# Causal mask of one-head diagonal units inside VectorE's maximum, and the split of row maxima on GpSimd

## The chip, the cores and the metric

The kernel runs on one core of one Trainium2 chip. The metric is the device time of one execution in microseconds (us), the median over several runs; lower is better. Engines are called by the names of the profile: PE is TensorE (PEld its weight loads), DVE is VectorE, ACT is ScalarE, POOL is GpSimd, SP issues the transfers.

## What is computed

The input is four sequences of 1024 tokens by 256. Each is normalised and goes two ways. One is a feed-forward block of 704 inner columns with a SiLU, whose output gates the other. The other is grouped-query attention (16 heads of 16, 4 key heads), an output projection and a mixture of 8 experts of which each token takes two:

```
logits = einsum('bqhd,bkhd->bhqk', q, k) * scale
logits = where(tril(ones((l, l))), logits, -inf)
attn = softmax(logits, axis=-1)
ao = einsum('bhqk,bkhd->bqhd', attn, v)
x = x + ao @ w_o           # then the experts, then: out = input + x * gate
```

What matters here is the softmax: it needs, for each query and head, the largest logit among the keys that the query may see (the causal mask takes out the later ones).

## The kernel before, in words

`body(b)` handles one of the four sequences. Its work runs in three stages: the dense block with the projections (`for j in range(CHUNKS * FM)`, twelve steps), attention (`for s in late`), and the experts (`for n in range(N_EX)`). Every engine has an in-order queue; they meet by semaphores, and the order of each queue is written out by the program.

Attention is done in two passes. The first finds row maxima. Its work is cut into units (`smax_units`): 128 queries (`qt`), up to 512 keys (`kn` from `k0`), and as many of the four heads of a key group as fit into 512 columns. For each unit PE multiplies queries by keys into one of two banks of `ps_spare` (L1335); if the unit ends on the diagonal, PE adds for each head a product of the identity with a 128x128 triangle `causal` of -1e30 above the diagonal (L1339). VectorE then reduces the bank to one maximum per query and head (L1038), into `mxa` or, for the second half of the keys, `mxb`. The two banks alternate: PE's unit n waits until VectorE has read unit n-2 (`bank_free`, semaphore `max_used`). A sequence has 152 units. Its units that hold one head and end on the diagonal are 64: 384 or 512 keys wide, one triangle product each, of the 128 triangle products of a sequence.

A group is a key group g with half c of the queries; a sequence has eight. After a group's last unit VectorE joins `mxa` and `mxb` (only for c = 1, L1046) and splits the negated maxima into three bf16 parts by four small chained instructions (L1051, L1052, L1054, L1055) into `mpart`. Four units later PE transposes the parts (`mrow`, L1348), VectorE copies them out (L1063) and a DMA puts them as three rows below the queries (L583); the matching three rows of `ks` hold ones, set once by GpSimd in the first sequence (`ones_below_k`, L696). So the second pass gets logits less their maximum from one product (L1507); ACT takes the exponential (L874), GpSimd zeroes the triangle of diagonal steps (L720), and PE multiplies with the values (L1533).

`attention_plan` writes the order: 41 steps of the first pass lead (`LEAD`), 36 of them beside the dense block's last six steps (`early_steps`), and the others are spread among the score steps by cost. GpSimd's queue holds, in the dense block, the lower halves of the hidden tile (L710), and in attention the triangle zeroing in the order of the plan (L720).

Of the kernel before, what the change touches and what calls it, by code (L numbers as in the profile page):

```python
# [7 lines left out]
P = 128  # L8
F32 = mybir.dt.float32
F32R = mybir.dt.float32r  # L10
BF16 = mybir.dt.bfloat16
# [33 lines left out]
def smax_units(c):  # L45

    units = []
    for qt in range(c * CT, (c + 1) * CT):
        for k0 in range(0, (qt + 1) * P, CH):
            kn = min(CH, (qt + 1) * P - k0)  # L50
            n = min(GH, CH // kn)
            units += [(qt, list(range(j, j + n)), k0, kn) for j in range(0, GH, n)]
    return units

# [123 lines left out]
def build(nc, x, w_q, w_k, w_v, w_o, attn_w, moe_w, gate_w, w1, w3, w2,  # L178
# [20 lines left out]
    with ctx:  # L199
# [32 lines left out]
        causal = sb("causal", [P, P], BF16)  # L232
# [117 lines left out]
        max_used = count("max_used", N_SPARE)  # L350
        mpart_done = count("mpart_done", N_HALF)
# [250 lines left out]
        def _(pool):  # L602
# [35 lines left out]
            for c in range(CHUNKS):  # L638
# [9 lines left out]
            nc.gpsimd.affine_select(out=causal[:, :], in_=causal[:, :], compare_op=ALU.is_ge, fill=NEG, base=0,  # L648
                                    pattern=[[-1, P]], channel_multiplier=1)
# [9 lines left out]
            def body(b):  # L659
# [30 lines left out]

                def ones_below_k():

                    pool.wait_ge(w_lo_done, len(staged))
                    pool.wait_ge(flo_done.sem, flo_done.at(b, TILES))
                    pool.wait_ge(ra_done.sem, ra_done.at(b, TILES))
                    nc.gpsimd.memset(ks[SROWS:SROWS + MROWS, :, :], 1.0).then_inc(ones_done, 1)  # L696
                    pool.wait_ge(ones_done, 1)
# [3 lines left out]
                for j in range(CHUNKS * FM):  # L701
                    for i in (2 * j + 2, 2 * j + 3):
                        if i < TILES:
                            rope(i)
                    if b == 0 and j == TILES:
                        ones_below_k()
                    pool.wait_ge(fhi_done.sem, fhi_done.at(b, j + 1))
                    if j >= 2:
                        pool.wait_ge(fd_ps.sem, fd_ps.at(b, j - 1))
                    nc.gpsimd.tensor_tensor(hd_lo[:, j % 2, :], sgf[:, j % 2, :], hd_hi[:, j % 2, :].bitcast(F32),  # L710
                                            ALU.subtract).then_inc(flo_done.sem, 1)

                for s in late:
                    pool_side([s])
                    if s[0] == "score" and s[3] >= s[2] * CT:
                        for pr in range(2):
                            n = 2 * order[s] + pr
                            wait_apart(pool, exp_done.sem, exp_done.at(b, n + 1))
                            v = pexp[:, n % 4, :, 0:P]
                            nc.gpsimd.affine_select(out=v, in_=v, compare_op=ALU.is_ge, fill=0.0, base=0,  # L720
                                                    pattern=[[0, 2], [1, P]], channel_multiplier=-1)\
                                .then_inc(tri_done.sem, 1)
# [177 lines left out]
        def _(dve):  # L900
# [79 lines left out]
            def body(b):  # L980
# [50 lines left out]
                def spare_step(s):  # L1031
                    if s[0] == "max":
                        _, g, c, u = s
                        qt, heads, k0, kn = units[c][u]
                        j0, nj = heads[0], len(heads)
                        dst = mxa[:, g % 2, j0:j0 + nj, qt] if k0 == 0 else mxb[:, g % 2, j0:j0 + nj, qt - CT]
                        dve.wait_ge(max_ps.sem, max_ps.at(b, spare[s] + 1))
                        last = nc.vector.reduce_max(  # L1038
                            dst, ps_spare[:, bank_of(s), 0:nj * kn].rearrange("p (j n) -> p j n", j=nj), AX_X)
                        last.then_inc(max_used.sem, 1)  # L1040
                        if u == len(units[c]) - 1:

                            dve.wait_ge(max_used.sem, max_used.at(b, spare[s] + 1))
                            ma = mxa[:, g % 2, :, c * CT:(c + 1) * CT]
                            if c:
                                link(nc.vector.tensor_tensor(ma, ma, mxb[:, g % 2, :, :], ALU.max))  # L1046
                            p0, p1, p2 = (mpart[:, g % 2, :, n, :].rearrange("p t j -> p j t") for n in range(3))
                            h = turn_of(g, c)
                            if h >= 2:
                                dve.wait_ge(max_ps.sem, max_ps.at(b, spare[("mrow", *GROUPS[h - 2])] + 1))  # L1050
                            link(nc.vector.tensor_scalar(p0, ma, -1.0, None, ALU.mult))  # L1051
                            link(nc.vector.scalar_tensor_tensor(out=mres[:, :, :], in0=ma, scalar=-1.0, in1=p0,  # L1052
                                                                op0=ALU.mult, op1=ALU.subtract))
                            link(nc.vector.tensor_copy(p1, mres[:, :, :]))  # L1054
                            nc.vector.tensor_tensor(p2, mres[:, :, :], p1, ALU.subtract)\  # L1055
                                .then_inc(mpart_done.sem, 1)
# [209 lines left out]
        def _(pe):  # L1266
# [27 lines left out]
            def body(b, whole):  # L1294
# [28 lines left out]
                def spare_step(s):  # L1323
                    if s[0] == "max":
# [7 lines left out]
                        for n, j in enumerate(heads):  # L1332
                            o = ps_spare[:, bank_of(s), n * kn:(n + 1) * kn]
                            diag = k0 + kn == (qt + 1) * P
# [3 lines left out]
                            if diag:  # L1338
                                ins = nc.tensor.matmul(o[:, kn - P:kn], identb[:, :], causal[:, :], start=False,  # L1339
# [273 lines left out]
DCHAIN_PER = 78  # L1613
PCHAIN_PER = 18
# [36 lines left out]
```

## Time and profile before

| | |
|---|---|
| median of three runs | 1202.29 us (1201.63 to 1205.46) |
| profiled execution | 1198.38 us, of which the span is 1196.7 us |
| PE busy | 1068.8 us (89%) |
| DVE busy | 845.0 us (71%) |
| ACT busy | 582.9 us (49%) |
| POOL busy | 342.5 us (29%) |

The profile is of one execution. Matmuls overlap in the pipeline and their ends are modelled, so PE's busy share is higher than its true load. Idle time of an engine is put down to what ended last before its instruction could start. The chain of waits follows the last instruction back through whatever released each step.

### The profile page before, as it was taken

To read this page: it belongs to the slowest core of one execution; us is meant where nothing else is said; L and a number is where in the kernel's file an instruction comes from. 1 tells how busy PE (TensorE), PEld (TensorE's weight loads), DVE (VectorE), ACT (ScalarE), POOL (GpSimd) and SP (SyncE) were. 2 spreads that over 40 slices of the span, in tenths; PEclk is the share of its full clock that TensorE was granted. 3 is DMA by queue.
4 is the path that set the end of the run, shared out by engine and by line. 5 is a ranking of instruction groups with operands and counts; after the bars stand their busy time and mean duration, and the time that the engine had idled before them with its cause. 6 is when DMAs were issued, how large, how long until landed. Compare 5 with 4: busy or idle time off the path is not lost.

```text
span 1196.7 us, 18872 instructions
## 1 busy us (share of the span) xinstructions
PE 1068.8 (89%) x6848; PEld 645.8 (54%) x6880; DVE 845.0 (71%) x1908; ACT 582.9 (49%) x905; POOL 342.5 (29%) x568
## 2 busy tenths in 40 slices
PE   1588998999988999999998999999999899989997
PEld 1555343368875434337886533335887543433786
DVE  7678888555677888835767888855577688884565
ACT  4452655643353565563335366565335345657342
POOL 5232311122442221123434231212254223112242
PEclk9999999999999999999999999999999999999999
DMA  7174000000129000000025500000011900000002
GB/s 202 56 88 47 1 2 2 18 19 1 60 62 119 2 2 2 2 19 18 18 88 71 64 2 1 2 18 19 1 54 57 123 8 2 2 1 19 19 18 71
DMA packets 49918, 41.31 MB, mean 35 GB/s; under 512 B 9824, under 2 KB 49312, under 8 KB 49824
## 3 DMA queue, kind: packets, MB, share of 16 engines
q1 hardware_dynamic: 49824, 40.08, 18.4%
q8 instruction: 56, 0.92, 0.3%
q14 instruction: 38, 0.31, 0.1%
HBM read 19.74 MB, written 4.19 MB: 20 GB/s over the span
## 4 chain that ended last, share of the span: by engine, by line
PE 66%; DVE 20%; ACT 4%; issue 4%; SPq 3%; DMA 2%; POOL 1%; DVEq 0%; ACTq 0%
PE ps_main L1273 19%; PE ps_acc L1273 11%; PE ps_spare L1335 10%; PE ps_acc L1533 9%; PE ps_main L1507 7%; DVE mxa L1038 6%; PE ps_spare L1273 3%; ACT pexp L874 2%; DVE sgf L1093 2%; DMA qs<-qkT 2%; PE ps_spare L1339 2%; DVE mxb L1038 2%; PE ps_spare L1357 1%; SPq L574 1%; SPq L576 1%
## 5 line engine op out<-in xcount | busy, mean ns | idle before, releaser
L874 ACT ACTIVATE pexp<-ps_main 128x1024 f32<-128x1024 f32 (+3 forms) x384 | 293.0, 809 | 190.9 <-PE ps_main L1507 188.6
L1038 DVE TENSOR_REDUCE mxa<-ps_spare 128x1 f32<-128x512 f32 (+3 forms) x432 | 271.7, 665 | 62.0 <-PE ps_spare L1339 34.6
L1335 PE MATMUL ps_spare<-ks,qs 96*128 96x512 bf16 (+3 forms) x768 | 226.1, 333 | 49.2 <-DVE mxa L1038 33.4
L720 POOL TENSOR_SCALAR_AFFINE_SELECT pexp<-pexp 128x256 f32<-128x256 f32 x256 | 103.5, 409 | 422.0 <-ACT pexp L874 419.7
L1335 PEld LDWEIGHTS ps_spare<-ks,qs 96*128 96x128 bf16 x768 | 73.3, 97 | 228.8 <-DVE mxa L1038 120.3
L1507 PE MATMUL ps_main<-qs,ks 99*128 99x512 bf16 (+3 forms) x768 | 175.5, 327 | 4.2 <-ACT pexp L874 4.0
L1533 PE MATMUL ps_acc<-pexp,vt 128*32 128x512 f32 (+3 forms) x1536 | 164.0, 499 | 0.7 <-POOL pexp L720 0.7
L728 POOL TENSOR_TENSOR gu_lo<-sgm,gu_hi 128x512 fp32r<-128x512 f32 x64 | 82.9, 1296 | 203.7 <-ACT gu_hi L893 203.7
L1038 DVE TENSOR_REDUCE mxb<-ps_spare 128x1 f32<-128x384 f32 (+3 forms) x176 | 109.2, 639 | 28.6 <-PE ps_spare L1339 25.9
L893 ACT ACTIVATE gu_hi<-sgm 128x512 fp32r<-128x512 f32 x64 | 40.4, 632 | 165.8 <-DVE sgm L1254 165.8
L710 POOL TENSOR_TENSOR hd_lo<-sgf,hd_hi 128x512 fp32r<-128x512 f32 x48 | 61.3, 1277 | 138.0 <-ACT hd_hi L826 138.0
L1507 PEld LDWEIGHTS ps_main<-qs,ks 99*128 99x128 bf16 x768 | 63.7, 98 | 68.3 <-ACT pexp L874 33.0
L1339 PE MATMUL ps_spare<-causal,identb 128*128 128x128 bf16 x512 | 100.0, 222 | 0.0
L1273 PE MATMUL ps_acc<-wd_hi,gu_hi 128*128 128x256 f32 x256 | 81.7, 319 | 0.0
L1273 PE MATMUL ps_acc<-wd_lo,gu_hi 128*128 128x256 f32 x256 | 71.5, 279 | 0.0
L1273 PE MATMUL ps_acc<-wd_hi,gu_lo 128*128 128x256 f32 x256 | 71.4, 279 | 0.0
L826 ACT ACTIVATE hd_hi<-sgf 128x512 fp32r<-128x512 f32 x48 | 30.3, 631 | 66.4 <-DVE sgf L1093 66.4
L1250 DVE TENSOR_TENSOR sgm<-ps_main,sgm 128x512 f32<-128x512 f32 x64 | 43.9, 685 | 25.2 <-PE ps_main L1273 16.6
L1533 PEld LDWEIGHTS ps_acc<-pexp,vt 128*32 128x32 f32 x1536 | 31.7, 108 | 48.6 <-issue 35.6
L1339 PEld LDWEIGHTS ps_spare<-causal,identb 128*128 128x128 bf16 x512 | 50.9, 99 | 6.0
L1273 PE MATMUL ps_main<-hmT_hi,wg_hi 128*128 128x512 f32 x128 | 53.7, 419 | 0.0
L1273 PE MATMUL ps_main<-hmT_hi,wu_hi 128*128 128x512 f32 x128 | 53.1, 415 | 0.0
(217 smaller groups left out, 2043.0 us busy)
## 6 DMA issues: line engine op xcount, KB each, us to landing
xr<-in_L_attn_x_dram SPq DMA_DIRECT2D x100, 128.0 KB, 2.1
qs<-qkT SPq DMA_DIRECT2D x96, 128.0 KB, 7.8
out_dram<-x SPq DMA_DIRECT2D x16, 256.0 KB, 2.3
ks<-qkT SPq DMA_DIRECT2D x48, 64.0 KB, 6.5
stage_w<-in_L_attn_w_dram SPq DMA_DIRECT2D x4, 512.0 KB, 6.2
stage_w<-in_L_attn_w_dram SPq DMA_DIRECT2D x1, 1024.0 KB, 5.8
stage_w<-in_L_ffn_gate_w_dram SPq DMA_DIRECT2D x1, 704.0 KB, 7.5
stage_w<-in_L_ffn_up_w_dram SPq DMA_DIRECT2D x1, 704.0 KB, 8.9
```

The costliest lines, as they stand in the source:

```text
L710: nc.gpsimd.tensor_tensor(hd_lo[:, j % 2, :], sgf[:, j % 2, :], hd_hi[:, j % 2, :].bitcast(F32), ALU.subtract).then_inc(flo_done.sem, 1)
L720: nc.gpsimd.affine_select(out=v, in_=v, compare_op=ALU.is_ge, fill=0.0, base=0, pattern=[[0, 2], [1, P]], channel_multiplier=-1)\
L728: nc.gpsimd.tensor_tensor(gu_lo[:, n % 3, :], sgm[:, n % 2, :], gu_hi[:, n % 3, :].bitcast(F32), ALU.subtract).then_inc(mlo_done.sem, 1)
L874: nc.scalar.activation(pexp[:, n % 4, :, 0:w], ps_main[:, 2 * pr:2 * pr + 2, 0:w], ACT.Exp, scale=SCALE).then_inc(exp_done.sem, 1)
L893: nc.scalar.activation(gu_hi[:, n % 3, :], sgm[:, n % 2, :], ACT.Copy).then_inc(mhi_done.sem, 1)
L1038: last = nc.vector.reduce_max(dst, ps_spare[:, bank_of(s), 0:nj * kn].rearrange("p (j n) -> p j n", j=nj), AX_X)
L1250: nc.vector.tensor_tensor(sgm[:, s, :], ps_main[:, 2 + s, :], sgm[:, s, :], ALU.mult)\
L1273: ins = nc.tensor.matmul(out_ap, a_sel(a[x], k), b_sel(bb[y], k), start=first and n == 0, stop=last and n == len(todo) - 1, skip_group_che ...
L1335: ins = nc.tensor.matmul(o, qs[0:SROWS, c, g * GH + j, (qt - c * CT) * P:(qt - c * CT + 1) * P], ks[0:SROWS, g, k0:k0 + kn], start=True, s ...
L1339: ins = nc.tensor.matmul(o[:, kn - P:kn], identb[:, :], causal[:, :], start=False, stop=True, skip_group_check=True)
L1507: ins = nc.tensor.matmul(ps_main[:, 2 * pr + j, 0:w], ks[0:SROWS + MROWS, g, kt * P:(kt + 1) * P], qs[0:SROWS + MROWS, c, g * GH + 2 * pr ...
L1533: ins = nc.tensor.matmul(ps_acc[j * VW:(j + 1) * VW, h % 2, q0:CH], vt[:, kt, g, :], pexp[:, (2 * n + j // 2) % 4, j % 2, 0:CH - q0], star ...
```

## The change

The 64 units of a sequence that hold one head and end on the diagonal lose their triangle product on PE. VectorE handles such a unit by one call of `tensor_tensor_reduce` that adds to the bank's columns, in place, the last `kn` columns of a mask that is now 512 columns wide, and takes the maximum of the sums, starting from the lowest float32. The other units stay as they were. The split of a group's maxima moves from VectorE to GpSimd as four instructions on the maxima themselves, not negated; the three rows of `ks` become -1 in place of 1. For c = 1 VectorE still joins `mxa` and `mxb` and now signals `ma_done`. VectorE's first unit of a group waits until the split of the group two before is done.

```diff
+LOWEST = -3.4028234663852886e38
+def masked_on_vector(unit):
+    qt, heads, k0, kn = unit
+    return len(heads) == 1 and k0 + kn == (qt + 1) * P
-        causal = sb("causal", [P, P], BF16)
+        causal = sb("causal", [P, CH], BF16)
...
 # GpSimd
-            nc.gpsimd.affine_select(out=causal[:, :], in_=causal[:, :], compare_op=ALU.is_ge, fill=NEG, base=0,
-                                    pattern=[[-1, P]], channel_multiplier=1)
+            nc.gpsimd.affine_select(out=causal[:, :], in_=causal[:, :], compare_op=ALU.is_ge, fill=NEG,
+                                    base=CH - P, pattern=[[-1, CH]], channel_multiplier=1)
+                def max_parts(s):
+                    if s[0] != "max" or s[3] != len(units[s[2]]) - 1:
+                        return
+                    _, g, c, _ = s
+                    h = turn_of(g, c)
+                    ma = mxa[:, g % 2, :, c * CT:(c + 1) * CT]
+                    p0, p1, p2 = (mpart[:, g % 2, :, n, :].rearrange("p t j -> p j t") for n in range(3))
+                    if c:
+                        wait_apart(pool, ma_done.sem, ma_done.at(b, g + 1))
+                    else:
+                        wait_apart(pool, max_used.sem, max_used.at(b, spare[s] + 1))
+                    if h >= 2:
+                        wait_apart(pool, max_ps.sem, max_ps.at(b, spare[("mrow", *GROUPS[h - 2])] + 1))
+                    link(nc.gpsimd.tensor_copy(p0, ma))
+                    link(nc.gpsimd.tensor_tensor(mres[:, :, :], ma, p0, ALU.subtract))
+                    link(nc.gpsimd.tensor_copy(p1, mres[:, :, :]))
+                    nc.gpsimd.tensor_tensor(p2, mres[:, :, :], p1, ALU.subtract).then_inc(mpart_done.sem, 1)
                 def ones_below_k():
...
+                    if ready:
+                        pool.wait_ge(mpart_done.sem, mpart_done.at(b, ready))
-                    nc.gpsimd.memset(ks[SROWS:SROWS + MROWS, :, :], 1.0).then_inc(ones_done, 1)
+                    nc.gpsimd.memset(ks[SROWS:SROWS + MROWS, :, :], -1.0).then_inc(ones_done, 1)
...
+                    for s in early[j][0] + early[j][1]:
+                        max_parts(s)
                 for s in late:
+                    max_parts(s)
                     pool_side([s])
 # VectorE
+                        if u == 0 and turn_of(g, c) >= 2:
+                            dve.wait_ge(mpart_done.sem, mpart_done.at(b, turn_of(g, c) - 1))
-                        last = nc.vector.reduce_max(
-                            dst, ps_spare[:, bank_of(s), 0:nj * kn].rearrange("p (j n) -> p j n", j=nj), AX_X)
+                        if masked_on_vector(units[c][u]):
+                            o = ps_spare[:, bank_of(s), 0:kn]
+                            last = nc.vector.tensor_tensor_reduce(o, o, causal[:, CH - kn:CH], 1.0, LOWEST,
+                                                                  ALU.add, ALU.max, dst)
+                        else:
+                            last = nc.vector.reduce_max(
+                                dst, ps_spare[:, bank_of(s), 0:nj * kn].rearrange("p (j n) -> p j n", j=nj), AX_X)
                         last.then_inc(max_used.sem, 1)
-                        if u == len(units[c]) - 1:
+                        if c and u == len(units[c]) - 1:
                             dve.wait_ge(max_used.sem, max_used.at(b, spare[s] + 1))
                             ma = mxa[:, g % 2, :, c * CT:(c + 1) * CT]
-                            if c:
-                                link(nc.vector.tensor_tensor(ma, ma, mxb[:, g % 2, :, :], ALU.max))
-                            link(nc.vector.tensor_scalar(p0, ma, -1.0, None, ALU.mult))
-                            link(nc.vector.scalar_tensor_tensor(out=mres[:, :, :], in0=ma, scalar=-1.0, in1=p0,
-                                                                op0=ALU.mult, op1=ALU.subtract))
-                            link(nc.vector.tensor_copy(p1, mres[:, :, :]))
-                            nc.vector.tensor_tensor(p2, mres[:, :, :], p1, ALU.subtract)\
-                                .then_inc(mpart_done.sem, 1)
+                            nc.vector.tensor_tensor(ma, ma, mxb[:, g % 2, :, :], ALU.max).then_inc(ma_done.sem, 1)
 # PE
-                            diag = k0 + kn == (qt + 1) * P
+                            diag = k0 + kn == (qt + 1) * P and not masked_on_vector(units[c][u])
-                                ins = nc.tensor.matmul(o[:, kn - P:kn], identb[:, :], causal[:, :], start=False,
+                                ins = nc.tensor.matmul(o[:, kn - P:kn], identb[:, :], causal[:, CH - P:CH], start=False,
```

## Rows read from the trace of the kernel before

**Rows 1.** The page, first line: the span.
```profile
span 1196.7 us, 18872 instructions
```

**Rows 2.** Windows: setup, maxima beside the dense block, attention; PE to POOL busy (instructions), PEclk, DMA.
```profile
30.00:40.00 10.00, 0.00 (x0) 0.00 (x0) 7.44 (x11) 4.37 (x5) 0.00 (x0) 1.00 0.52 163
...
367.00:404.00 37.00, 33.36 (x205) 20.68 (x206) 29.88 (x60) 11.38 (x19) 8.00 (x7) 1.00 0.63 71
404.00:521.00 117.00, 108.64 (x788) 44.03 (x786) 91.20 (x195) 69.26 (x96) 24.23 (x60) 0.99 0.02 6
```

**Rows 3.** Chain, by line: window 367:404, then window 404:521.
```profile
by line: PE ps_main L1273 28.8%; DVE mxa L1038 18.8%; PE ps_spare L1335 16.3%; DMA qs<-qkT 15.6%; DVE sgf L1093 12.2%; PE ps_acc L1273 11.0%; PE ps_spare L1339 6.3%; ACT pexp L874 2.8%; issue 2.0%; PE ps_main L1507 1.2%; PE ps_spare L1348 1
...
by line: PE ps_acc L1533 22.2%; PE ps_spare L1335 20.1%; PE ps_main L1507 15.3%; DVE mxa L1038 9.3%; DVE mxb L1038 5.1%; ACT pexp L874 4.5%; PE ps_acc L1273 3.7%; PE ps_spare L1339 3.0%; PE ps_spare L1357 2.7%; issue 2.5%; DVE mpart L1055 1
```

**Rows 4.** Waits of PE, 404:521: total us, times, longest.
```profile
PE ps_spare L1335 <- DVE mxa L1038: 5.1, 10, 1.3
```

**Rows 5.** Chain in order of time, 171 to 190: start us, us, what.
```profile
172.36 0.46 DVE mpart L1051
...
173.30 0.23 DVE mpart L1055
173.53 1.17 DVE mxa L1038 x2
...
176.50 0.06 PE ps_spare L1339
```

**Rows 6.** VectorE's groups, shapes apart: busy us, mean ns, idle before.
```profile
L1038 DVE TENSOR_REDUCE mxa<-ps_spare 128x1 f32<-128x512 f32 x320 | 207.6, 684 | 29.3 <-PE ps_spare L1335 25.0 <-PE ps_spare L1339 2.7
...
L1250 DVE TENSOR_TENSOR sgm<-ps_main,sgm 128x512 f32<-128x512 f32 x64 | 43.9, 685 | 25.2 <-PE ps_main L1273 16.6 <-ACT sgm L888 8.6
...
L1093 DVE SCALAR_TENSOR_TENSOR sgf<-ps_main,scale_u,sgf 128x512 f32<-128x512 f32 x48 | 35.9, 748 | 8.2 <-ACT sgf L817 4.4 <-PE ps_main L1273 2.0
...
L1038 DVE TENSOR_REDUCE mxb<-ps_spare 128x1 f32<-128x384 f32 x64 | 34.5, 554 | 10.9 <-PE ps_spare L1339 9.3
...
L1022 DVE TENSOR_TENSOR rr<-ps_spare,qkT 128x384 f32<-128x384 f32 x32 | 17.7, 553 | 21.4 <-ACT qkT L783 21.4
...
L1055 DVE TENSOR_TENSOR mpart<-mres,mpart 128x16 bf16<-128x16 f32 x32 | 10.0, 312 | 1.1
L1054 DVE CAST mpart<-mres 128x16 bf16<-128x16 f32 x32 | 9.7, 303 | 1.1
...
L1051 DVE TENSOR_SCALAR mpart<-mxa 128x16 bf16<-128x16 f32 x32 | 7.5, 234 | 1.1
L1052 DVE SCALAR_TENSOR_TENSOR mres<-mxa,mpart 128x16 f32<-128x16 f32 x32 | 7.1, 223 | 1.1
...
L973 DVE TENSOR_REDUCE low_max<-low_max 128x1 f32<-128x3 f32 x1 | 0.2, 156 | 0.0
```

**Rows 7.** Timeline of VectorE, body 1: start us, us, engine, line, what.
```profile
375.61 1.92 DVE L1038 TENSOR_REDUCE mxa<-ps_spare 128x1 f32<-128x512 f32 x3
```

**Rows 8.** GpSimd's groups, shapes apart.
```profile
L674 POOL TENSOR_TENSOR ra<-qk,cos_t 128x64 f32<-128x64 f32 x32 | 11.1, 345 | 0.0
...
L651 POOL TENSOR_SCALAR_AFFINE_SELECT pick<-pick 128x1024 bf16<-128x1024 bf16 x3 | 4.6, 1534 | 0.3
...
L632 POOL TENSOR_TENSOR ptmp<-rstd 128x4 f32<-128x4 f32 x10 | 2.7, 266 | 0.0
```

**Rows 9.** Timeline of GpSimd, then VectorE, 87.6 to 94 (body 0).
```profile
89.87 3.51 POOL L696 MEMSET ks<- 3x4096 bf16 x1
...
90.08 3.36 DVE L1054 CAST mpart<-mres 128x16 bf16<-128x16 f32 x1
```

**Rows 10.** Timeline, 509.5 to 512.3: the last group's maxima (body 1).
```profile
510.62 0.18 DVE L1046 TENSOR_TENSOR mxa<-mxa,mxb 128x16 f32<-128x16 f32 x1
...
510.93 0.41 POOL L720 TENSOR_SCALAR_AFFINE_SELECT pexp<-pexp 128x256 f32<-128x256 f32 x1 [1.74 <-ACT pexp L874]
...
512.17 0.33 PE L1348 MATMUL ps_spare<-identb,mpart 128*12 128x128 bf16 x3 [0.40 <-DVE mpart L1055]
```

More of the change, by code:

```diff
@@ L350, in build @@
         max_used = count("max_used", N_SPARE)
+        ma_done = count("ma_done", NKV)
         mpart_done = count("mpart_done", N_HALF)
@@ L694, in ones_below_k @@
                     pool.wait_ge(flo_done.sem, flo_done.at(b, TILES))
+                    ready = sum(s[0] == "max" and s[3] == len(units[s[2]]) - 1 for j in range(TILES)
+                                for s in early[j][0] + early[j][1])
+                    if ready:
+                        pool.wait_ge(mpart_done.sem, mpart_done.at(b, ready))
                     pool.wait_ge(ra_done.sem, ra_done.at(b, TILES))
-                    nc.gpsimd.memset(ks[SROWS:SROWS + MROWS, :, :], 1.0).then_inc(ones_done, 1)
+                    nc.gpsimd.memset(ks[SROWS:SROWS + MROWS, :, :], -1.0).then_inc(ones_done, 1)
                     pool.wait_ge(ones_done, 1)
@@ L1040, in spare_step @@
                         last.then_inc(max_used.sem, 1)
-                        if u == len(units[c]) - 1:
+                        if c and u == len(units[c]) - 1:
                             dve.wait_ge(max_used.sem, max_used.at(b, spare[s] + 1))
                             ma = mxa[:, g % 2, :, c * CT:(c + 1) * CT]
-                            if c:
-                                link(nc.vector.tensor_tensor(ma, ma, mxb[:, g % 2, :, :], ALU.max))
[L1047 to L1050, printed above, removed]
-                            link(nc.vector.tensor_scalar(p0, ma, -1.0, None, ALU.mult))
-                            link(nc.vector.scalar_tensor_tensor(out=mres[:, :, :], in0=ma, scalar=-1.0, in1=p0,
-                                                                op0=ALU.mult, op1=ALU.subtract))
-                            link(nc.vector.tensor_copy(p1, mres[:, :, :]))
-                            nc.vector.tensor_tensor(p2, mres[:, :, :], p1, ALU.subtract)\
-                                .then_inc(mpart_done.sem, 1)
@@ L1610, in _ @@
                     body(b, True)
-DCHAIN_PER = 78
-PCHAIN_PER = 18
+DCHAIN_PER = 50
+PCHAIN_PER = 42
 _INS = ['L0_attn_x', 'L0_attn_w_q', 'L0_attn_w_k', 'L0_attn_w_v', 'L0_attn_w_o', 'L0_attn_attn_norm_w',
```

## The prediction

> **What bounds the kernel now.** I read the page's first line, then busy times by stage, then the chain of waits by stage, then PE's waits, then single groups and stretches of the timeline. The span is 1196.7 us [rows 1]; the profiled execution, 1198.4, is 3.9 below the median of the runs, so I sum against 1198.4 and add 3.9 at the end. The four sequences repeat, and I read the second one.
>
> The windows show where the change acts: in 37 us in which the leading maxima run beside the dense block, and in the 117 us of attention. In both, DVE is busy for about 80% (29.9 of 37.0, 91.2 of 117.0) and PE for over 90% [rows 2]. The experts' stage is not touched. Neither engine has much room, and the chain says how they share the path. Beside the dense block the maxima hold 18.8% of the chain and the triangle products 6.3%; in attention the maxima hold 9.3% and 5.1%, the triangle products 3.0%, and PE's three other large lines 57.6% together [rows 3]. So PE sets most of attention, and DVE sets stretches of it. PE's true idle time before a unit, ended by a maximum, is 5.1 us in attention, in ten places of up to 1.3 us [rows 4]. That is what a quicker DVE can give back as long as PE's own work stays.
>
> **The change part by part.**
>
> *Triangle products.* A product on the chain takes 0.06 us, start to start [rows 5], though its row lasts longer, since products overlap. Of the 128 in a sequence 64 go. All on the path, they are worth 64 x 0.06 = 3.8 us a sequence; all in the shade of DVE, nothing. The chain says in between: 6.3% of 37 is 2.3 us for the 58 products that belong to the lead, of which 26 go: 1.05. In attention 3.0% of 117 is 3.5 us for 70, of which 38 go: 1.9. Together -3.0 a sequence.
>
> *The masked maximum.* A maximum over 512 columns takes 0.684 us, one over 384 takes 0.554. No row shows an instruction that adds, writes back to the bank and keeps a maximum. The nearest with two inputs, one of them in PSUM, take 0.685 at 512 and 0.553 at 384, as long as the plain maximum; with a third operand 0.748 at 512; and the smallest instruction that writes one number per partition takes 0.156 [rows 6]. So the lower bound of the extra price is 0 (no row with two inputs is shorter by more than a nanosecond, so I see no gain), and the upper one is 0.064 + 0.156 = 0.22, if the result leaves by an instruction of its own at full length. Three plain maxima in a row take 1.92, where three times 0.684 is 2.05: neighbours overlap by 0.06 [rows 7]. I take 0.156 - 0.06 = 0.10. On DVE's whole load that is 64 x 0.10 = 6.4 a sequence. On the path by the chain: 7.0 us of maxima in the lead (18.8% of 37) and 16.8 in attention (14.4% of 117) are 11 and 26 units at 0.64; of the lead's 38 units 26 are masked, of attention's 114 it is 38, so about 7.5 and 8.7 of them: 16 x 0.10 = +1.6 a sequence. The bounds are 0 and 16 x 0.22 = 3.5, or 14 if DVE came to set every unit.
>
> The Trainium skill, VectorE: DVE Perf Modes, section Two Vector instructions with no wait between them, says that an operation which also writes out its accumulator is two instructions. No run so far shows it; the same page, section The TRN2 errata, puts the fixed part of an instruction at about 150 cycles of 0.96 GHz. An estimate by that page is 0.156 us more per masked unit, and the sum of this part would be +2.5 in place of +1.6. It speaks against the change, and as a mechanism it is the slower rival below.
>
> *The split leaves DVE.* Four instructions of 0.312, 0.303, 0.234 and 0.223 [rows 6] are 1.07 us a group, 8.6 a sequence. On the chain they stand as one lump from 172.36 to 173.53 [rows 5], during which no bank comes free. In attention five groups are split: 5.4 us, and L1055 has between 1 and 2% of the chain there [rows 3], 1.2 to 2.3 us, where its five rows would have 5 x 0.312 = 1.6: they are mostly on the path. In the lead they don't appear in the chain's line; I count them at nothing there. When the lump goes, PE's own queue is late next. I take half: -2.7 a sequence, with bounds of 0 and -5.4; PE's 5.1 us of idle time [rows 4] is about as much.
>
> *One lump in the first sequence.* GpSimd's memset of the three rows of `ks` (3.51 us) ran beside DVE's L1054, which took 3.36 us [rows 9] in place of (9.7 - 3.36) / 31 = 0.20 as a rule [rows 6]. After the change the copies that sit before that memset are GpSimd's own, so DVE runs on. This gives 3.36 - 0.20 = 3.2 once, less what the memset now delays behind it in GpSimd's queue (the next lower half, L710), for which I take 0.7: -2.5, bounds 0 and -3.2.
>
> *The split on GpSimd.* The nearest rows are 0.266 for 4 columns and 0.345 for 64 [rows 8]; for 16 I take 0.28, so a group needs 4 x 0.28 = 1.12, and with gaps as in DVE's lump, which stands as 1.17 on the chain [rows 5], about 1.2. (The Trainium skill, GPSIMD Engine Reference, section 3.1, has a two-input operation at 1.96 times VectorE's time for 2048 elements; by it a group would need 2.1. These rows are for few columns and decide.) Behind it wait the triangle zeroings of attention (L720), and PE's value products wait for these. In the dense block GpSimd's next instruction is L710 of the next step, microseconds later; I cost it at nothing there. In attention the last group is the tightest: the join starts at 510.62, a zeroing at 510.93, and PE waits 0.40 for the last part, until 512.17 [rows 10]. There the parts would end about as late as now, and the zeroing come after them. I take +0.8 a sequence over the five groups; bounds 0 and 5 x 1.2 = 6.0.
>
> *The rest.* DVE's new wait before a group's first unit is for a split finished a whole group earlier; behind it stand the units, but it is over long before. The wider mask costs GpSimd two setup instructions, at most as long as the 1.53 us select on 1024 columns [rows 8], before it waits for the weights; GpSimd is idle all through 30 to 40 [rows 2], which hides them.
>
> *The sum.* By the chain: -3.0 + 1.6 - 2.7 + 0.8 = -3.3 a sequence, -13.2 for four, and -2.5: -15.7. By loads: PE loses 3.8 and DVE 8.6 - 6.4 = 2.2 a sequence, and whichever sets the end gets between these, less 0.8: -1.4 to -3.0, with the lump of the first sequence -8 to -14.5. I take -13: 1198.4 - 13 = 1185.4, and with 3.9 it is 1189.
>
> **The rivals.**
>
> *The masked maximum is dear (slower).* The place is DVE in all 64 units; the mechanism is a separate read-out at full length plus a slower in-place pass over the bank. At 0.22 DVE's load grows by 64 x 0.22 - 8.6 = 5.5 a sequence, at 0.30 by 10.6. Half of it on the path, with the triangle products worth half (-1.5) because PE waits more, and +0.8 for GpSimd: +2.0 or +4.6 a sequence, less 2.5 once: 1208 or 1218. It decides from about 0.2. For it: no row shows the operation, and every row with a third operand is longer. Against: two-input rows cost no more than a maximum.
>
> *GpSimd's queue takes the gain.* If the split holds up a zeroing in most groups, or PE waits for the transposed parts, some 3 of the 6.0 us a sequence come back: about 1200. For it: the row at 510.93 stands just where the parts would run. Against: PE transposes the other groups' parts four units later.
>
> *The lumps were worth more.* If all 5.4 come back: -3.0 + 1.6 - 5.4 = -6.8 a sequence, -27, and -3.2: 1172. Against it: PE is busy for 93% of attention.
>
> *The change moves nothing that counts.* The triangle products hide behind DVE and the lumps are refilled: 1202.
>
> **How the numbers follow.** Forecast 0.50 (1181 to 1197 by itself), dear maximum 0.20, GpSimd's queue 0.13, more than forecast 0.12, nothing 0.05. A measurement of this kernel can tell about 0.3%, 3.6 us, from no change: faster is below 1198.7, same up to 1205.9. Faster: 0.50 + 0.12 + half of GpSimd's case = 0.68; slower: nearly all of the dear maximum, 0.19; same 0.13. The range from 1177 to 1210 leaves out half of the large gain and the dearer half of the slower case.
>
> **What would show it.** The triangle row (L1339) falls to 256. A VectorE group of 256 stands in the place of plain maxima, in all forms with its read-out not over 0.79 at 512 and 0.66 at 384; over 0.2 more each, the prediction is wrong on the slow side. The four rows of the split stand on POOL at 0.2 to 0.35, and no long copy beside the memset. PE's idle time ended by a maximum falls below 5.1 in an attention window; a wait of PE on POOL in the transposes over 0.5 us a group, or of the value products, would show GpSimd's case.

## The result, and the profile after

The changed kernel takes 1175.45 us, median of four runs (1174.66 to 1175.91), beside 1202.44 (1201.63 to 1205.46) for the kernel before: a ratio of 0.977 (0.9753 to 0.9788), 27.0 us less. The forecast was 1189, with a range from 1177: the gain is twice the size that I forecast. It lies near the 1172 of the rival "The lumps were worth more".

The profiled execution took 1175.91, 22.5 less than that of before, which lay 3.9 below its median. Page of after, its first lines; PE, DVE and POOL answer to the table of before:

```profile
span 1174.2 us, 18673 instructions
...
PE 1051.0 (90%) x6624; PEld 631.6 (54%) x6624; DVE 824.9 (70%) x2036; ACT 582.7 (50%) x905; POOL 373.5 (32%) x696
```

I cut each sequence at four events: its first maximum, its first exponential, its last maximum and its last exponential. This gives three stages (lead, attention, tail). Times in us, for sequences one to four, read off the timelines of ACT and VectorE:

| stage | before | after | change, all four |
|---|---|---|---|
| lead | 38.45, 35.40, 35.43, 36.55 | 35.02, 35.00, 35.02, 35.02 | -5.8 |
| attention | 106.33, 106.82, 106.32, 106.31 | 101.92 four times | -18.1 |
| tail | 21.80 each | 21.87 each | +0.3 |
| rest of the program | 537.8 | 538.9 | +1.1 |

So the gain is in attention, 4.5 us a sequence, and in the lead of the first sequence, 3.4. The rest of the program, which the change hardly touches, lies anywhere from 535 to 541 in the profiles of this study. Most of that is in the stretch up to the first maximum of all (80.4 us before, 82.1 after, up to 84.6 elsewhere). What sets it I have not found, and a difference of 4 us in a total is therefore not read as an effect.

Two entries of before are out of line: the second attention and the fourth lead. In both, and in no other stage of the table, the granted clock of PE fell for a few us from 1.00 to 0.50, the lower of its two levels (1.2 GHz). Beside an undisturbed attention of before, 106.32, after is 4.4 shorter.

Windows of after, sequence two, with the columns of [rows 2]: the lead beside the dense block, then attention as cut above. The second fence has the same cut of before, and its third sequence, which the clock left undisturbed (the third number from the end).

```profile
361.00:398.00 37.00, 32.05 (x180) 19.95 (x180) 28.93 (x74) 11.80 (x19) 11.12 (x19) 1.00 0.70 72
397.58:499.50 101.92, 96.06 (x683) 38.56 (x682) 87.09 (x212) 61.90 (x84) 25.40 (x70) 1.00 0.01 2
```

```profile
403.77:510.59 106.82, 99.69 (x722) 41.54 (x720) 88.97 (x189) 61.96 (x84) 21.84 (x54) 0.98 0.01 2
689.20:795.52 106.32, 98.37 (x722) 40.91 (x720) 89.09 (x189) 61.95 (x84) 21.81 (x54) 1.00 0.01 2
```

VectorE's busy time in attention fell by only 1.9 us, since the masked maxima have an additional row each. Yet attention is 4.4 to 4.9 shorter. The busy times do not say what changed; the waits do. Waits of PE and of its weight loads (PEld) in the same stretch of after, then of before for the loads (PE's row of before is [rows 4]):

```profile
PE ps_spare L1366 <- DVE mxa L1081: 2.1, 6, 0.6
...
PEld ps_spare L1366 <- DVE mxa L1081: 17.5, 39, 0.9
```

```profile
PEld ps_spare L1335 <- DVE mxa L1038: 22.4, 44, 1.6
```

In this row PE waits for a bank 6 times and at most 0.6 us, where it was 10 times and up to 1.3; with the other rows that wait for a maximum before a unit it is 3.8 us, where it was 5.8. The waits that went are the long ones, as long as a lump of the split (1.17 on the chain [rows 5]). In the chain of after no split of VectorE stands, and one group's split on GpSimd does (1.24 us from 402.47). The maxima of both kinds hold 11.7 + 6.8 + 1.8 = 20.3% of attention:

```profile
by line: PE ps_acc L1564 19.7%; PE ps_spare L1366 18.3%; PE ps_main L1538 13.3%; DVE mxa L1081 11.7%; DVE ps_spare L1078 6.8%; issue 4.5%; ACT pexp L910 3.5%; PE ps_spare L1388 3.1%; PE ps_acc L1304 2.8%; DVE mxb L1081 1.8%; DVE hm L1219 1.
```

The groups of after, shapes apart, that answer to [rows 6 and 8]: plain and masked maxima with the read-out (DVE), the split (POOL), the triangle products that remain (PE).

```profile
L1081 DVE TENSOR_REDUCE mxa<-ps_spare 128x1 f32<-128x512 f32 x256 | 166.9, 685 | 28.5 <-PE ps_spare L1366 27.0
L1078 DVE CUSTOM_DVE_ANT_0 ps_spare<-ps_spare,causal 128x512 f32<-128x512 f32 x128 | 86.8, 714 | 3.9 <-PE ps_spare L1366 2.9
L1078 DVE CUSTOM_DVE_ANT_0 ps_spare<-ps_spare,causal 128x384 f32<-128x384 f32 x128 | 70.7, 569 | 18.0 <-PE ps_spare L1366 17.5
...
L1078 DVE DVE_READ_ACCUMULATOR2_ANT mxa<- 128x1 f32 x128 | 18.2, 142 | 0.0
...
L718 POOL TENSOR_TENSOR mpart<-mres,mpart 128x16 bf16<-128x16 f32 x32 | 8.6, 269 | 2.6
L717 POOL CAST mpart<-mres 128x16 bf16<-128x16 f32 x32 | 8.2, 255 | 2.1
L715 POOL CAST mpart<-mxa 128x16 bf16<-128x16 f32 x32 | 8.1, 254 | 21.5 <-DVE mxa L1087 17.0 <-DVE mxa L1078 4.3
L716 POOL TENSOR_TENSOR mres<-mxa,mpart 128x16 f32<-128x16 f32 x32 | 7.4, 232 | 2.7
...
L1370 PE MATMUL ps_spare<-causal,identb 128*128 128x128 bf16 x256 | 42.4, 220 | 0.0
```

By the rows a masked maximum costs 0.714 + 0.142 = 0.86 at 512 columns and 0.71 at 384. That is not its price, as the timeline shows. VectorE of after, sequence two; then GpSimd and VectorE about the memset in the first:

```profile
369.60 0.69 DVE L1078 CUSTOM_DVE_ANT_0 ps_spare<-ps_spare,causal 128x512 f32<-128x512 f32 x1
370.20 0.14 DVE L1078 DVE_READ_ACCUMULATOR2_ANT mxa<- 128x1 f32 x1
370.20 0.73 DVE L1078 CUSTOM_DVE_ANT_0 ps_spare<-ps_spare,causal 128x512 f32<-128x512 f32 x1
370.85 0.14 DVE L1078 DVE_READ_ACCUMULATOR2_ANT mxa<- 128x1 f32 x1
370.85 0.73 DVE L1078 CUSTOM_DVE_ANT_0 ps_spare<-ps_spare,causal 128x512 f32<-128x512 f32 x1
...
91.21 0.26 POOL L715 CAST mpart<-mxa 128x16 bf16<-128x16 f32 x1
91.55 0.23 POOL L716 TENSOR_TENSOR mres<-mxa,mpart 128x16 f32<-128x16 f32 x1
91.84 0.26 POOL L717 CAST mpart<-mres 128x16 bf16<-128x16 f32 x1
92.18 0.27 POOL L718 TENSOR_TENSOR mpart<-mres,mpart 128x16 bf16<-128x16 f32 x1
92.66 3.51 POOL L729 MEMSET ks<- 3x4096 bf16 x1 [0.21 <-POOL mpart L718]
...
93.03 1.29 DVE L1081 TENSOR_REDUCE mxa<-ps_spare 128x2 f32<-128x512 f32 x2 [1.11 <-PE ps_spare L1370]
94.36 0.75 DVE L1124 SCALAR_TENSOR_TENSOR sgf<-ps_main,scale_u,sgf 128x512 f32<-128x512 f32 x1
```

The read-out starts together with the next masked maximum, at 370.20 and 370.85. From start to start a masked maximum takes 0.65. Three plain ones in a row take 1.92 [rows 7], so (1.92 - 0.684) / 2 = 0.62 from start to start: a price of 0.03. Over all places in this trace where two such maxima of 512 columns follow without a pause, the mean is 0.627 for the masked (56 places) and 0.613 for the plain (120), a price of 0.014. It lies between 0.01 and 0.03. The split takes 1.24 from 91.21 to the end of its last part on GpSimd, and during the memset VectorE's maxima run at their usual length.

### The profile page after: what moved, and what is told of

Its sections match the earlier page's. It is cut to its first block, busy times and chain, and to the rows that moved or that the text cites. A ratio compares the mean times of both kernels' runs of the same rounds, so it can differ in the third digit from the quotient of the medians.

```text
span 1174.2 us, 18673 instructions
## 1 busy us (share of the span) xinstructions
PE 1051.0 (90%) x6624; PEld 631.6 (54%) x6624; DVE 824.9 (70%) x2036; ACT 582.7 (50%) x905; POOL 373.5 (32%) x696
## 4 chain that ended last, share of the span: by engine, by line
PE 60%; DVE 22%; issue 5%; ACT 5%; DMA 3%; SPq 3%; POOL 2%; DVEq 0%; ACTq 0%
PE ps_main L1304 18%; PE ps_acc L1304 10%; PE ps_acc L1564 8%; PE ps_spare L1366 8%; PE ps_main L1538 6%; DVE ps_spare L1078 5%; DVE mxa L1081 5%; PE ps_spare L1304 3%; ACT pexp L910 3%; DMA qs<-qkT 2%; DVE sgf L1124 2%; PE ps_spare L1388 1%; SPq L584 1%; PE ps_spare L1598 1%; SPq L586 1%
## 5 line engine op out<-in xcount | busy, mean ns | idle before, releaser
L1366 PE MATMUL ps_spare<-ks,qs 96*128 96x512 bf16 (+3 forms) x768 | 223.9, 331 | 41.1 <-DVE mxa L1081 12.0
L1081 DVE TENSOR_REDUCE mxa<-ps_spare 128x1 f32<-128x512 f32 (+2 forms) x304 | 198.6, 686 | 56.1 <-PE ps_spare L1370 27.2
L1366 PEld LDWEIGHTS ps_spare<-ks,qs 96*128 96x128 bf16 x768 | 70.8, 97 | 221.1 <-DVE mxa L1081 77.0
L1078 DVE CUSTOM_DVE_ANT_0 ps_spare<-ps_spare,causal 128x384 f32<-128x384 f32 (+1 forms) x256 | 156.3, 641 | 22.0 <-PE ps_spare L1366 20.5
L684 POOL TENSOR_TENSOR ra<-qk,cos_t 128x256 f32<-128x256 f32 x64 | 34.4, 563 | 60.7 <-ACT vt L813 39.4
L853 ACT ACTIVATE sgf<-ps_main,scale_g 128x512 f32<-128x512 f32 x48 | 32.9, 684 | 41.1 <-PE ps_main L1304 41.1
```

The source lines that it names most:

```text
L1078: last = nc.vector.tensor_tensor_reduce(o, o, causal[:, CH - kn:CH], 1.0, LOWEST, ALU.add, ALU.max, dst)
L1081: last = nc.vector.reduce_max(dst, ps_spare[:, bank_of(s), 0:nj * kn].rearrange("p (j n) -> p j n", j=nj), AX_X)
L1366: ins = nc.tensor.matmul(o, qs[0:SROWS, c, g * GH + j, (qt - c * CT) * P:(qt - c * CT + 1) * P], ks[0:SROWS, g, k0:k0 + kn], start=True, s ...
```

## The experiments

Three theories were put up. **Lumps**: four chained small instructions on VectorE keep both banks from coming free, and nearly all of their time was on the path; the masked maximum costs 0.03 to 0.05. **Triangles**: most of the gain is the 256 products that PE no longer does. **Dear read-out**: the masked maximum costs its rows, 0.16 to 0.17 a unit, and hides a still larger gain. In the expectations they are L, T and D. All ratios are to the kernel before, run beside each experiment; its medians there are 1200.8 to 1201.4, up to 1.6 below the 1202.4 that stands beside after. A difference to after, in us of the medians, is therefore good to about 2 us; the stages of a profile agree from sequence to sequence much better, mostly to 0.1 us where the granted clock stayed at 1.00.

**The mask alone.** Before, with the masked maximum in place of the 256 products; the split stays on VectorE.

```
-diag = k0 + kn == (qt + 1) * P
+diag = k0 + kn == (qt + 1) * P and not masked_on_vector(units[c][u])
...
+if masked_on_vector(units[c][u]):
+    last = nc.vector.tensor_tensor_reduce(o, o, causal[:, CH - kn:CH], 1.0, LOWEST, ALU.add, ALU.max, dst)
```

> The kernel before with the mask moved alone: the 64 one-head diagonal units of a sequence are masked in VectorE's maximum and lose their triangle product; the split of the maxima stays on VectorE. Theory L (the lumps of the split on VectorE were nearly all on the path, and the masked maximum costs only 0.03 to 0.05 us from start to start): the triangle products give some 12 us and the masked maxima take back 3 to 9, so 3 to 9 us faster than before, ratio 0.992 to 0.998. Rival T (PE's queue sets attention, and the triangle products are the gain): 14 to 18 us faster, ratio about 0.987.

1193.31 us (1192.83 to 1196.06), ratio 0.9939 (0.9915 to 0.9963): 8.1 less. Attention is 105.38 in three of the four sequences (before: 106.3) and 106.93 in the third, in which the granted clock fell to 0.50 for a few us.

**The split alone.** Before, with the split on GpSimd; PE keeps all triangles, VectorE its plain maxima. Against after:

```
-diag = k0 + kn == (qt + 1) * P and not masked_on_vector(units[c][u])
+diag = k0 + kn == (qt + 1) * P
...
-if masked_on_vector(units[c][u]): ... tensor_tensor_reduce ...
+last = nc.vector.reduce_max(...)
```

> The kernel before with the split moved alone: the row maxima are split on GpSimd, all triangle products stay on PE and all maxima are plain. Theory L: 17 to 23 us faster than before (5.4 us of split a sequence in attention and 3 once), ratio about 0.984. Rival T: 3 to 8 us, ratio about 0.995.

1180.91 us (1180.64 to 1181.72), ratio 0.9835 (0.9808 to 0.9862): 20.5 less, three quarters of the whole. Its attention takes 102.48 in all four sequences, 3.84 less than an undisturbed one of before; its first lead takes 35.42 in place of 38.45, the later ones 35.40 as before. Window and PE's wait, second sequence:

```profile
399.79:502.27 102.48, 97.83 (x722) 40.87 (x720) 85.39 (x173) 61.95 (x84) 25.23 (x70) 1.00 0.01 2
```

```profile
PE ps_spare L1361 <- DVE mxa L1076: 2.2, 6, 0.7
```

The two parts add up to 28.6, the whole change is 27.0: they are nearly independent.

**No mask.** After, with plain maxima in the 64 units; these units leave the causal mask out.

```
-if masked_on_vector(units[c][u]): ... tensor_tensor_reduce ...
+last = nc.vector.reduce_max(...)
```

> The changed kernel with plain maxima in the 64 units, so that the mask is left out there altogether (neither PE nor VectorE applies it). It takes the price of the masked maximum alone away. Theory L (0.03 to 0.05 us a unit, about half of it on the path): 4 to 8 us faster than the changed kernel, about 1169, ratio to before 0.972. Rival D (the read-out of 0.14 us counts in full): 256 x 0.16, half on the path, 20 us faster, about 1155, ratio 0.961.

1171.17 us (1170.23 to 1171.58), ratio 0.975 (0.9723 to 0.9776): 4.3 below after. By the stages it is 0.65 in each attention and 0.5 in each lead, 4.6 together. So all 256 masked maxima together cost about 4 us on the path, and the dear read-out is out: at 0.16 a unit VectorE would carry 41 us more, and half of that on the path would be 20.

**Triangles back.** After, with the 256 products on PE again; the masked maximum stays, so the mask is added twice in these units.

```
-diag = k0 + kn == (qt + 1) * P and not masked_on_vector(units[c][u])
+diag = k0 + kn == (qt + 1) * P
```

> The changed kernel with the 256 triangle products issued on PE again beside the mask on VectorE (the mask is then added twice). It puts back PE's part alone. Theory L: 6 to 10 us slower than the changed kernel, about 1183, ratio to before 0.984. Rival T: 14 to 18 us slower, about 1191, ratio 0.991.

1183.21 us (1182.72 to 1184.65), ratio 0.9856 (0.9829 to 0.9883): 7.8 above after; by the stages 1.2 in each attention and 0.9 in each lead, 8.3 together. The products are worth about 8 of the 27.0, so the triangles are not the gain's main part.

**Memset late.** Before, with GpSimd's memset behind the first split, so that the two no longer run side by side.

```
+pool.wait_ge(mpart_done.sem, mpart_done.at(b, 1))
...
 nc.gpsimd.memset(ks[SROWS:SROWS + MROWS, :, :], 1.0)
```

> The kernel before with one wait more: GpSimd's single memset of the three rows of ks starts only when the first split is done, so that it no longer runs beside VectorE's copy of 3.36 us. All theories: that copy falls to 0.2 and the lead of the first sequence from 38.4 to 35.4, 3 us faster than before, ratio 0.9975. Rival (the memset then delays GpSimd's lower half and PE): under 1 us.

1197.09 us (1194.12 to 1201.28), ratio 0.996 (0.9946 to 0.9974): 3.7 less. The first lead is 35.42 (38.45 before), 3.0 less: the one row of 3.36 us [rows 9] was on the path at nearly its full length. The attention of this profile took 108.11 in three sequences and 106.32 in one, though nothing in it was changed. The windows of sequences three and four show the difference: in each of the three long ones the granted clock fell to 0.50 twice, in the fourth not at all.

```profile
690.35:798.46 108.11, 101.17 (x722) 41.95 (x720) 88.97 (x189) 61.98 (x84) 21.91 (x54) 0.97 0.01 2
977.96:1084.28 106.32, 98.35 (x722) 40.90 (x720) 89.10 (x189) 61.96 (x84) 21.89 (x54) 1.00 0.01 2
```

**The lump back.** After, with four chained instructions of the old shapes put back on VectorE at each group's end, into scratch that nobody reads. GpSimd's split stays.

```
+link(nc.vector.tensor_scalar(p0, ma, -1.0, None, ALU.mult))
...
+link(nc.vector.scalar_tensor_tensor(out=dres[:, :, :], in0=ma, scalar=-1.0, in1=p0,
+                                    op0=ALU.mult, op1=ALU.subtract))
...
+link(nc.vector.tensor_copy(p1, dres[:, :, :]))
...
+link(nc.vector.tensor_tensor(p2, dres[:, :, :], p1, ALU.subtract))
```

> The changed kernel with four chained small instructions put back on VectorE at each group's end, on scratch, as the split was; the split itself stays on GpSimd. If the split's 1.07 us a group on VectorE are the gain, 17 us slower than the changed kernel (about 1192, ratio to before 0.992), all of it in attention: first exponential to last maximum 106 a sequence in place of 101.9, the lead as it is. If the gain of the split came from elsewhere (GpSimd finishing the parts earlier for PE's transposes), under 5 us.

1189.84 us (1188.32 to 1191.54), ratio 0.991 (0.9886 to 0.9934): 14.4 above after. Attention is 105.67 in the first two sequences (101.92 in after) and 105.86 and 106.07 in the others; the leads, in which three lumps stand as well, are the 35.0 of after. Windows, then waits, of its second sequence:

```profile
399.98:505.65 105.67, 96.59 (x683) 38.60 (x682) 90.47 (x228) 61.90 (x84) 25.31 (x70) 1.00 0.01 2
```

```profile
PE ps_spare L1391 <- DVE mxa L1099: 5.4, 11, 1.3
...
PEld ps_spare L1391 <- DVE mxa L1099: 21.6, 41, 1.6
```

PE's waits are those of before again (5.1 in ten places, up to 1.3 [rows 4]), without any split on VectorE that PE or GpSimd needs. So it is neither the parts' lateness nor GpSimd: it is VectorE's time at that place. Four lumps lie between the first exponential and the last maximum (the fifth that the prediction counted comes behind the last maximum). They take 0.92, 0.92, 1.00 and 0.91, which is 3.75 together, and attention is 3.75 longer: in attention a lump costs its whole length. It stands whole in the chain, here from 428.21:

```profile
428.21 0.20 DVE dpart L1076
...
428.43 0.19 DVE dres L1078
...
428.64 0.23 DVE dpart L1081
...
428.90 0.24 DVE dpart L1083
```

The third and fourth attention show a second cost. Behind one lump in each the granted clock fell, after PE had stood waiting; here the lump starts at 763.58:

```profile
763.50:768.20 4.70, 3.11 (x28) 1.00 (x27) 4.45 (x16) 2.08 (x4) 1.69 (x6) 1.00 0.01 2
768.20:771.60 3.40, 3.40 (x26) 1.65 (x22) 1.84 (x4) 1.12 (x3) 2.87 (x8) 0.50 0.01 4
```

In the four profiles with such lumps (before, the mask alone, the memset late, this one) the clock fell in 7 of the 16 attentions, each time within 5 us behind a lump, and that made an attention 0.2 to 1.8 us longer. In the five with 41 leading steps and no lump in attention (after, the split alone, no mask, triangles back, the spread in attention) it fell in none of 20. (In the run below that spreads the lump everywhere it fell in one, from the end of the lead on.)

**The lump spread, everywhere and in attention alone.** Is it VectorE's load, or its lying in one piece? The same four instructions, one behind each of the next four maxima; first for all groups, then only for those that end in attention, with the lump kept in the lead.

```
-if False and lump:
+if True and lump:                      # behind each maximum
     lump_step()
...
-while lump and (not False or turn_of(g, c) == N_HALF - 1):     # at the group's end
+while lump and (not True or turn_of(g, c) == N_HALF - 1):      # everywhere
+while lump and (s not in late or turn_of(g, c) == N_HALF - 1): # in attention alone
     lump_step()
```

> As the run with the four instructions put back, but one behind each of the next four maxima (all four at once only for the last group). Theory Load (in attention any microsecond on VectorE is on the path): as slow as the lump, about 1190 to 1192. Theory Lump (it counts because no bank comes free for 1.07 us on end): at least half of it goes, 1180 to 1184.

> The changed kernel with the four instructions put back on VectorE's scratch: in a lump for the three groups that end beside the dense block, spread behind the next four maxima for the groups of attention. Load and place of the lead are those of the run with lumps. Theory Lump: attention 103.6 a sequence as in the spread run and lead 35.0, so about 7 us slower than the changed kernel, half of what the lumps cost. Theory Load: 105 and more, as slow as with lumps, 15 us.

Everywhere: 1190.44 us (1189.21 to 1191.51), ratio 0.9909 (0.9886 to 0.9931), as much as the lump itself, which missed what the lump theory expected. Its profile says why. Attention is 103.6, but the lead is 40.66 in the first sequence and 36.61 to 37.43 in the others (35.0 in after and with the lump). In the first lead a copy, now later, again ran beside the memset (VectorE's timeline), and behind it, from 96.6 on, the granted clock was 0.50 for 6.8 us:

```profile
94.05 1.68 DVE L1081 CAST dpart<-dres 128x16 bf16<-128x16 f32 x1
```

Why the other leads grew by 1.6 and more I can only argue (the clock fell at the end of the fourth alone): VectorE's queue serves the dense block there, too, and each small instruction stands before one of its passes.

In attention alone: 1179.06 us (1177.77 to 1182.54), ratio 0.9828 (0.9797 to 0.9859): 3.6 above after, where the lump cost 14.4. Its leads are 34.99, its attention 103.61:

```profile
397.38:500.99 103.61, 96.56 (x683) 38.38 (x682) 90.28 (x228) 62.01 (x84) 25.42 (x70) 1.00 0.01 2
```

```profile
PE ps_spare L1391 <- DVE mxa L1099: 2.8, 7, 0.9
...
PEld ps_spare L1391 <- DVE mxa L1099: 20.2, 43, 1.2
```

VectorE does the same instructions (228) and is as busy as with the lump (90.28, 90.47), and attention is 2.1 us shorter. Of the lump's 3.75, 1.7 are its load, and 2.1 come of its lying in one piece.

**The lead's length.** With less on VectorE the number of leading steps might have another best value. One constant was changed: `LEAD = 41` to 37, 43, 45 and 49.

> The changed kernel with 37 leading steps in place of 41, so four maxima move from before the first score into attention. If VectorE's load sets attention, ACT's first exponential starts some 2 us earlier and the last maximum ends as before: within 3 us of the changed kernel. If the units before the first score stand on the path by themselves, up to 8 us faster, about 1168.

> The changed kernel with 43 leading steps in place of 41: two maxima more before the first score. With 37 steps the lead was 0.3 us a sequence shorter and attention at least 2.4 longer. If VectorE's load goes on setting attention: lead +0.3 to +1.3, attention -1.2, so between 3 us faster and even. If the 41 steps sit at a turning point: slower by 2 us or more.

> The same with 45 leading steps: lead +0.6 to +2.6 a sequence, attention -2.4 if VectorE's load sets it: between 6 us faster and 1 us slower. If 41 is a turning point: slower by 4 us or more.

> The same with 49 leading steps: eight maxima more before the first score, while ACT has nothing to do. Lead +2 to +5 a sequence, attention -4.8 at most: between 8 us faster and 8 us slower; if ACT's and PE's scores then become the bound of attention, slower.

| LEAD | us (range) | ratio to before | lead, attention, summed over four |
|---|---|---|---|
| 37 | 1189.55 (1186.66 to 1190.43) | 0.9895 (0.9872 to 0.9919) | 138.7, 421.9 |
| 41 (after) | 1175.45 (1174.66 to 1175.91) | 0.977 (0.9753 to 0.9788) | 140.0, 407.7 |
| 43 | 1175.89 (1173.58 to 1180.09) | 0.9807 (0.9776 to 0.9838) | 144.2, 403.3 |
| 45 | 1189.46 (1186.13 to 1196.66) | 0.9918 (0.9891 to 0.9945) | 149.3, 409.8 |
| 49 | 1199.77 (1196.12 to 1203.2) | 0.999 (0.9972 to 1.0008) | 163.0, 408.2 |

At 43 the lead gives away what attention gains (547.8 and 547.6 for both stages together); 37, 45 and 49 are slower by 14 us and more, outside the ranges that the theory of VectorE's load gave. Nothing better than after was found. Part of this is the granted clock: it fell to 0.50 in two attentions at 37 (107.07 and 105.85, beside 104.65 and 104.33), in all four at 45 and 49, and in none at 41 and 43. How 45 and 49 would do without that no run shows. At 49 PE itself runs out of work at the lead's end (windows, columns as before; the granted clock is the third number from the end):

```profile
403.00:406.00 3.00, 1.76 (x10) 0.61 (x8) 2.96 (x8) 2.21 (x4) 0.00 (x0) 1.00 0.01 3
406.00:409.00 3.00, 2.29 (x5) 0.40 (x4) 3.00 (x11) 0.00 (x0) 0.00 (x0) 0.61 0.01 4
409.00:412.00 3.00, 2.87 (x7) 0.99 (x8) 2.31 (x5) 0.79 (x1) 1.00 (x4) 0.50 0.01 3
412.00:416.00 4.00, 4.00 (x20) 1.72 (x17) 2.04 (x4) 2.38 (x4) 1.23 (x3) 0.50 0.03 7
```

VectorE is busy throughout from 403 to 409 while PE is busy for 4.05 of these 6 us. Then the granted clock falls to 0.50, the lower of its two levels (1.2 GHz), and a product of 512 columns (L1366) takes 0.61 us by its row, where it takes 0.39 from 420 on, at 1.00.

## Why the prediction was wrong

**The split leaves DVE: the step that failed.** It read: "When the lump goes, PE's own queue is late next. I take half: -2.7 a sequence, with bounds of 0 and -5.4". The split alone shortened an attention by 3.84, with GpSimd's side already in it, and the lump put back lengthened it by 3.75. The forecast for both sides was -2.7 + 0.8 = -1.9. Nor was the 5.4 right: only four of the five groups end before the last maximum, and a lump's rows are 0.97 without the one long copy, which the mean of 0.303 holds. The four lumps of before take 1.18, 1.08, 1.18 and 1.12 on the timeline, 4.6 together. So at least 84% of a lump's time in before, and all of it in the lump put back, was on the path, not half. Two things in the rows should have told me. The lump stands whole on the chain, at 1.17 with no other work in it [rows 5]. And PE's longest wait, 1.3 [rows 4], is as long as a lump: while VectorE splits, one bank waits to be read and the other one, too, and PE has no third. PE being busy for 93% of attention did not speak against that; its few pauses were these. When the lump went PE's wait in its own row fell from 5.1 to 2.1, and its queue did not refill the gap. That VectorE also waited at a split, for PE's transposes of two groups earlier, is not the cause: the lump put back has no such wait and costs as much.

**The sum by loads pulled it further.** I chose -13 between the chain's -15.7 and the loads' -8 to -14.5. Busy time knows no lumps: the spread and the lump have the same load and differ by 2.1 us a sequence in attention. With 15.4 in attention for the split and 3.0 for the first lead, and my own -5.6 for the mask, the sum would have been -24.0, beside 22.5 between the two profiles.

**From 22.5 to 27.0: what the sum left out.** I summed against the profiled execution and added 3.9 for the median. But the four runs of after lie within 1.3 us, and its profiled one is the slowest of them: the 3.9 did not come back. The runs of before spread from 1196.9 to 1205.5. Of the 41 that stand beside the experiments, the 16 with a mean granted clock of at most 0.990 have a median of 1202.7, the 8 with 0.994 or more one of 1199.5; after's four have 0.997 or 0.998. So some of the 27.0 may be that the clock falls less often once the lumps are gone; no run here separates that, and it stays open. That the total came near the rival's 1172 is partly luck: that rival had all of 5.4 come back and nothing from the clock.

**GpSimd: +0.8 forecast, at most 0.7 measured.** The group takes 1.24 (about 1.2 forecast), its rows 0.23 to 0.27 (0.2 to 0.35 forecast). PE waits for it in the transposes (L1379) four times in the whole program, 1.4 us together: that is the tight last group of each sequence [rows 10], and no dearer than before, when VectorE made the parts (1.6). The value products wait 0.8 us for GpSimd's zeroings, 0.7 before. If the lumps of before were on the path whole, 4.6 less 3.84 is what GpSimd's side takes back in an attention; if they were not, it takes less. Before a split GpSimd stands idle 21.5 us in all, waiting for VectorE; it had room.

**One lump in the first sequence: right.** -2.5 forecast, 3.0 to 3.4 in the leads, and 3.7 in the total of the memset moved alone. I took 0.7 for the memset's delay of GpSimd's queue; nothing of it shows.

**In the lead: nothing, right.** The later leads fell from 35.4 to 35.0 (the fourth, with its fall of the clock, from 36.55). The split has no part in that: with the split alone they stay at 35.40, and with the lump put back at 35.0. There the same lumps cost nothing.

**Triangles and masked maximum: right in sum.** The two together were put at -5.6; measured alone -8.1, and 5.5 from the split alone to after. Each was overrated: the products are worth 7.8 (12 forecast), the mask costs 4.3 (6.4 forecast). I had taken 0.10 a unit; the timeline shows 0.01 to 0.03. My limit of 0.79 and 0.66 for the rows with the read-out was passed (0.86 and 0.71), though not the 0.2 more (0.88 and 0.75) that was to show the slow side. The sign was badly chosen, since rows overlap. The Trainium skill, VectorE: DVE Perf Modes, section Two Vector instructions with no wait between them, says that an operation that writes out its accumulator is two instructions. This trace agrees: the read-out has a row of its own, 142 ns. But the additional 0.156 that I worked out from that page's fixed part is not what a unit costs; the read-out starts with the next unit, and the measurement decides.

**The other signs.** The triangle products fell to 256, no long copy stands beside the memset, and PE's idle time fell: these held.

## What to carry to other kernels

When two engines share a ring of two buffers, look for the places where the second engine does anything other than empty buffers: in attention, with PE busy for over 90%, such a piece cost its whole length, and the granted clock behind it now and then. The sign is a wait of the first engine as long as the piece. It is no rule for every stage: beside the dense block the same pieces cost nothing. Move such a piece to an idle engine, or spread it one instruction behind each buffer, but test the spread in each stage for itself, since the queue may serve another stage there. And take the price of an instruction from start to start in a timeline, not from its row.

## What the hardware showed that I had not expected

A read-out with a row of 142 ns cost 0.01 to 0.03 us a unit; it starts together with the next operation (370.20 and 370.85). Sixteen-column instructions took 1.01 us per four on GpSimd (0.254 + 0.232 + 0.255 + 0.269), about as much as on VectorE, where they take 0.97 without the one long copy (1.07 by the means of [rows 6]). A copy of 16 columns on VectorE that starts beside GpSimd's memset of three rows ends with it: it took 3.36 us in one kernel (until 93.44, the memset until 93.38 [rows 9]) and 1.68 in another, while plain maxima out of PSUM beside the same memset kept their length (1.29 for two). And PE's granted clock fell from 1.00 to 0.50 behind stretches in which PE waited for VectorE: 4.05 us busy of 6 at the end of a lead of 49 steps, 3.11 of 4.7 behind a lump.
